# Attention values in one undivided run of eight matmuls per step, with a later wait for the reciprocals

### What is the reference?

```python
def _msa(x, w_qkv, w_proj):                      # inside stages 1 and 3
    attn = softmax(einsum('bhnd,bhmd->bhnm', q, k) / sqrt(DK))
    y = einsum('bhnm,bhmd->bhnd', attn, v)
    return y @ w_proj
...
def _L0_attn_ref(x, w_qkv, w_proj, b_proj, rel_bias_table):   # stage 2
    scores = einsum('bhqd,bhkd->bhqk', q, k) * scale + compute_bias(N, N, rel_bias_table)
    out = einsum('bhqk,bhkd->bhqd', softmax(scores), v)
    return out @ w_proj.T + b_proj
...
x = x + 0.5 * _L0_ffn_ref(_layernorm(x), ...)    # _msa and a mixture of 8 experts
x = x + _L0_attn_ref(_layernorm(x), ...)
x = x + 0.5 * _L0_ffn_ref(_layernorm(x), ...)
```

### What was edited?

The values of a step are one run of eight instructions over all 512 columns, done two steps behind in the first half of a step; the second half has none. The wait for `heads_sb` is set after the wait for `taken`. The heads' reciprocals on VectorE and the scaling on GpSimd move from 7 and 6 steps ahead of the output's step to 5 and 4.

```diff
@@ pool_between
-            if since == -6:
+            if since == -4:
                 pool_heads(pool, n, b, h)
@@
-    def pe_pv(pe, step, part_):
+    def pe_pv(pe, step):
         u, t = divmod(step, UNIT_STEPS)
-        kt, columns = t % KT, slice(part_ * HALF // 2, (part_ + 1) * HALF // 2)
-        if kt == 0:
-            columns = slice(0, HALF)
-            if step:
-                pe.wait_ge(heads_sb, step // KT)
+        kt = t % KT
         pe.wait_ge(taken, seat["exp", u, 4 * t + 3] + 1)
+        if kt == 0 and step:
+            pe.wait_ge(heads_sb, step // KT)
         for j in range(4):
-            last = pe.matmul(heads_bank[32 * j:32 * j + VC, columns],
-                             k.v[:, batch_of(u) * KT + kt, u % QUADS * 4 + j, :], probs[:, step % 3 * 4 + j, columns],
-                             start=kt == 0, stop=kt == KT - 1 and part_ == 1)
-        if part_ == 1:
-            last.then_inc(pv, 1)
-
-    def pe_values(pe, step, i):
-        if i == 0 and 2 <= step <= STEPS + 1:
-            pe_pv(pe, step - 2, 1)
-        if i == 1 and 1 <= step <= STEPS and (step - 1) % KT:
-            pe_pv(pe, step - 1, 0)
+            last = pe.matmul(heads_bank[32 * j:32 * j + VC, :], k.v[:, batch_of(u) * KT + kt, u % QUADS * 4 + j, :],
+                             probs[:, step % 3 * 4 + j, :], start=kt == 0, stop=kt == KT - 1)
+        last.then_inc(pv, 1)
@@ pe_step
-            pe_values(pe, u * UNIT_STEPS + t, i)
+            if i == 0 and u * UNIT_STEPS + t >= 2:
+                pe_pv(pe, u * UNIT_STEPS + t - 2)
@@ dve_between
-            if step == output_step(n, b, h) - 7:
+            if step == output_step(n, b, h) - 5:
                 dve_heads(dve, n, b, h)
@@ tensor's main loop
-                else:
-                    for i in range(2):
-                        pe_values(pe, step, i)
+                elif step < STEPS + 2:
+                    pe_pv(pe, step - 2)
```

### Where does the old version spend its time?

One profiled execution on the slowest core, in us unless ns is written; L12 is line 12 of the kernel. 1 busy time (PEld: TensorE's weight loads), 2 busy tenths in 40 slices (PEclk: granted clock), 3 DMA queues, 4 the chain that ended last, 5 costly groups with the idle time before them and its releaser, 6 DMA issues.

```text
span 2788.5 us, 63358 instructions
## 1 busy us (share of the span) xinstructions
PE 2426.4 (87%) x25036; PEld 947.0 (34%) x25036; DVE 1937.1 (69%) x3144; ACT 2036.4 (73%) x3822; POOL 870.1 (31%) x1101
## 2 busy tenths in 40 slices
PE   2249999998999999999999999999998998998824
PEld 1013322532432443443333333332233433433424
DVE  2438888588678578568778788888896686596000
ACT  1038888888887877678778777788887887887711
POOL 2116461451261251323432313113141043043061
PEclk9569999999998999999999999999999999999957
DMA  3423322721522633533333332301103303303314
GB/s 110 148 79 93 109 53 75 239 56 47 134 73 63 174 92 124 157 120 123 111 104 123 111 114 62 99 19 43 48 14 94 93 14 96 106 14 85 94 47 132
DMA packets 232929, 257.43 MB, mean 92 GB/s; under 512 B 24828, under 2 KB 188988, under 8 KB 227992
## 3 DMA queue, kind: packets, MB, share of 16 engines
q1 hardware_dynamic: 221368, 244.98, 29.8%
q0 software_dynamic: 11264, 8.40, 1.7%
HBM read 189.54 MB, written 76.15 MB: 95 GB/s over the span
## 4 chain that ended last, share of the span: by engine, by line
PE 61%; DVE 14%; ACT 8%; issue 6%; SPq 4%; POOL 3%; DMA 2%; another core or an unknown queue 1%; POOLq 0%; ACTq 0%; DVEq 0%
PE psum L945 21%; PE psum L866 12%; DVE maxes L1247 11%; PE psum L907 10%; ACT probs L1123 4%; PE psum L928 4%; PE psum L1071 4%; PE psum L888 2%; PE psum L987 2%; PE psum L1060 2%; ACT L1123 2%; DVE biased L1252 1%; SPq L549 1%; SPq L545 1%; DMA neg_max<-neg_parts 1%
## 5 line engine op out<-in xcount | busy, mean ns | idle before, releaser
L1123 ACT ACTIVATE probs<-psum 128x512 f32<-128x512 f32 x3072 | 1658.3, 599 | 383.6 <-PE psum L907 204.0
L1247 DVE TENSOR_REDUCE maxes<-psum 128x2 f32<-128x1024 f32 x1216 | 1435.8, 1220 | 512.5 <-PE psum L866 482.6
L945 PE MATMUL psum<-probs,v_ones 128*9 128x256 f32 (+1 forms) x11520 | 950.9, 403 | 0.1
L907 PE MATMUL psum<-q_staged,k_staged 51*128 51x512 bf16 (+1 forms) x3072 | 663.8, 386 | 136.1 <-DMA q_staged<-neg_max 63.4
L866 PE MATMUL psum<-k_staged,q_staged 48*128 48x512 bf16 x3072 | 615.5, 397 | 87.8 <-DVE maxes L1247 42.1
L1252 DVE CUSTOM_DVE_ANT_0 biased<-psum,strips 128x512 bf16<-128x512 f32 x640 | 413.0, 687 | 127.0 <-PE psum L866 110.1
L690 POOL CAST neg_parts<-neg_row_max 16x128 bf16<-16x128 f32 x96 | 26.9, 280 | 1428.9 <-ACT neg_row_max L1148 1428.9
L866 PEld LDWEIGHTS psum<-k_staged,q_staged 48*128 48x128 bf16 x3072 | 148.4, 93 | 721.3 <-issue 323.0
L907 PEld LDWEIGHTS psum<-q_staged,k_staged 51*128 51x128 bf16 (+1 forms) x3072 | 259.6, 95 | 312.7 <-ACT probs L1123 146.5
L945 PEld LDWEIGHTS psum<-probs,v_ones 128*9 128x9 f32 x11520 | 172.0, 89 | 394.0 <-issue 280.3
L928 PE MATMUL psum<-near,ident_b 64*64 64x256 bf16 (+4 forms) x3840 | 149.1, 251 | 0.0
(11 more groups left out here) (139 smaller groups left out, 1605.8 us busy)
## 6 DMA issues: line engine op xcount, KB each, us to landing
m_w<-in_w SPq DMA_DIRECT2D x240, 256.0 KB
near<-bias_near SPq DMA_DIRECT2D x16, 1920.0 KB, 9.7
q_staged<-q_parts SPq DMA_DIRECT2D x96, 192.0 KB
k_staged<-k_parts SPq DMA_DIRECT2D x96, 192.0 KB
strips<-bias_strips SPq DMA_DIRECT2D x16, 1152.0 KB, 5.2
q_parts<-p_part SPq DMA_DIRECT2D x24, 384.0 KB
k_parts<-p_part SPq DMA_DIRECT2D x24, 384.0 KB
bias_cuts<-bias_window SPq DMA_DIRECT2D x4, 1920.0 KB
```

Of the source, the lines that this page charges most:

```text
L907: mm_ = pe.matmul(bank[:, :], k.kst[p][rows_, j // 2, kt * P:(kt + 1) * P], k.qst[p][rows_, j // 2, half * HALF:(half + 1) * HALF], start= ...
L945: last = pe.matmul(heads_bank[32 * j:32 * j + VC, columns], k.v[:, batch_of(u) * KT + kt, u % QUADS * 4 + j, :], probs[:, step % 3 * 4 + j ...
L1123: act.activation(probs[:, step % 3 * 4 + e % 4, :], bank[:, :], ACT.Exp).then_inc(taken, 1)
L1247: dve.reduce_max(maxes[u % 2][:, half, 2 * i:2 * i + 2, t, chunk], slot, AX.X).then_inc(drained, 1)
```

### What were the times without the change?

| | before |
|---|---|
| median of 3 runs | 2783.82 us |
| profiled execution, its own time | 2790.29 us |
| its span | 2788.5 us |
| TensorE busy | 2426.4 us (87%) |
| ScalarE busy | 2036.4 us (73%) |
| VectorE busy | 1937.1 us (69%) |
| value matmuls (L945) | x11520, 950.9 us |
| exponentials (L1123) | x3072, 1658.3 us |
| plain row-maximum reductions (L1247) | x1216, 1435.8 us |
| chain that ended last | PE 61%, DVE 14%, ACT 8%, issue 6% |
| granted TensorE clock, mean | 0.939 |

### Did it help?

The kernel now needs 4.6% more time.

The kernel after takes 2912.69 us, the median of 8 runs (2910.86 to 2916.8), against 2785.92 us for the kernel before, run beside it (median of 8). The ratio is 1.0456, 95% interval 1.0438 to 1.0474: 127 us slower. The profiled execution took 2913.12 us, its span is 2911.3 us, and the mean granted TensorE clock is 0.952 (0.939 before).

A forecast was written before the change was run, and what follows sets the result against it. A loop through ScalarE and the three-bank ring was taken to bound steps at about 2.6 us; 97 us (plain stages) plus 76 (middle), less some 7 hidden, gave about +165 us: 2950 us, range 2850 to 3040.

The forecast's parts named there:

- TensorE's saving is not what counts: In the value matmuls, an undivided run saves TensorE 0.12 us in each of 672 steps, at most 81 us.
- A plain step of about 2.6 us, ScalarE idle for 0.4 us: Through the three-bank ring, the loop closes in each step: about 2.6 us instead of 2.18, ScalarE idle about 0.4 us.
- some 60 steps beside expert matmuls would hide the loss and bring 7 us: Of 576 steps, some 60 beside expert matmuls long enough to hide the loss; some 7 us taken off the sum.
- The total of +165 us: Whole kernel: 97 us in the plain stages plus 76 in the middle stage, less some 7 us hidden: about 165 us slower.
- 97 for the two outer stages together: Plain stages, where VectorE already holds a step to 2.36 us at times: 324 steps at 0.3 us, 97 us lost.
- 76 for the middle one: Middle stage: about 190 steps at 0.4 us each, 76 us lost.
- The mis-sized term: Loss per step away from a half's end: 0.3 us in the plain stages, 0.4 us in the middle stage.
- The steps around a half's end change little: Of every eight steps, the two around a half's end change little and were charged no loss.
- The reciprocals are off the path: The reciprocals, moved later by the change, are off the path; no time was charged for them.
- The strongest way to the other side: Work between steps lets ScalarE catch up, TensorE alone bounds, most of 81 us returns: 2725 us; faster by over 1% 0.08.

### Why the kernel became slower, and where the prediction held

**The main cause is a loop through ScalarE and the three banks, closed by the place of the values.** The second score of a step needs the bank of the third score of the step before, and so waits for that one's exponential; the values stand behind this second score, and the next third score behind the values. With the whole run between the two score pairs of a step, the time from the third score's exponential to the same exponential of the next step is 0.65 + 0.32 + 0.98 + 0.22 + 0.42 = 2.59 us: exponential and bank release, second score, values, maximum's scores, third score. Before, with half a run there (0.55 us and not 0.98), the same sum is 2.16 us, ScalarE (0.544 us per exponential) went without a pause and a plain step took 2.18 us. This is shown by moving single matmul pairs: with the maximum's pair taken out of that stretch (0.22 us) the loop fell to 2.37 us and the kernel to 2804.4 us; with the step's other maximum pair put into it as well, 2.80 us and 3044.9 us. TensorE's instructions are the same in all three. It is not the undivided form: with the values in two parts of 256 columns again, but both in the first half of a step, the kernel took 2928.5 us. And it is the length of the run there: with half of its columns left out a plain step took 2.26 us (and the kernel 2780.6 us in one execution, in which the clock was lower, 0.903, and cost some 88 us by estimate). A chain of waits that goes PE, ACT, PE, ACT (ScalarE's share from 8% to 21%) with neither engine full is what such a loop looks like.

**That TensorE's saving is not what counts: right, though it was sized too low.** The prediction took 0.12 us per step, from 2 x 0.55 to 0.98 us for the values. It is about 0.22: the second score pair is also followed by a maximum directly (0.22 us) and not by values (0.31), and steps in which the loop doesn't bind now take 1.95 us, where TensorE's own pace was 2.18. This is won in few steps only: 52 took less than 2.0 us, 18 before.

**A plain step of about 2.6 us, ScalarE idle for 0.4 us: right** in the time of a step in the loop (2.59), a little low in the idle time (0.52), because four exponentials after a pause take 2.06 us and not 2.18.

**That some 60 steps beside expert matmuls would hide the loss and bring 7 us: wrong.** Four steps with experts took 16.50 us before and 17.47 after in the most frequent case, and 16.94 and 17.52 in the other; over the 34 such groups that is 22 us of loss, where the sum took 7 off. The expert matmuls open banks of the same ring, and the exponentials of the last scores come later. The timeline after has a wait of 0.47 us ahead of the experts; in the kernel before they start 0.20 us behind the start of the same L881 transpose, without a wait:

```profile
533.30 0.38 PE L907 MATMUL psum<-q_staged,k_staged 51*128 51x512 bf16 x2
533.61 0.28 PE L881 MATMUL psum<-ident,row_max 128*16 128x128 f32 x1
534.36 2.94 PE L1048 MATMUL psum<-m_yt,m_w 128*128 128x128 f32 x24 [0.47 <-ACT probs L1111]
```

**The total of +165 us: 38 us too high, by a term at nothing and by a mis-sized one, and partly saved by luck.** Measured from the starts of the first scores, the loss is 37.9 us in the first stage, 50.1 in the second and 35.7 in the third, where the prediction had 97 for the two outer stages together and 76 for the middle one. What the sum had at nothing is TensorE's clock. Between the first and the last score it stood at the lower of its two levels, 1.2 GHz and not 2.4, for 109 us before and for 51 us after. The windows from 2100 to 2400 us (PE busy, PEld busy, DVE busy, ACT busy, POOL busy, clock, DMA share, GB/s), first before, then after, show it:

```profile
2100.00:2400.00 300.00, 277.28 (x2553) 112.50 (x2551) 210.36 (x224) 244.17 (x449) 68.72 (x96) 0.95 0.31 81
```

```profile
2100.00:2400.00 300.00, 273.00 (x1883) 90.47 (x1879) 224.87 (x254) 232.53 (x451) 75.10 (x112) 0.98 0.20 52
```

Of the 96 groups of eight steps, 83 had the same time at 1.2 GHz in both kernels, mostly none, and these lost 130 us, 1.57 us each. The other 13 had 58 us less at 1.2 GHz after, and took 6 us less in all, where 13 x 1.57 would be 20 us more. So the clock gave some 27 us back, by this estimate from one execution of each kernel; the mean clock was 0.936 to 0.945 in 20 runs of the kernel before and 0.949 to 0.954 in ten of the kernel after. Why it fell less often was not tested.

The mis-sized term is the loss per ordinary step. The prediction charged 0.3 and 0.4 us to all of them, 173 us; the steps outside the expert groups lost 101 us. The 155 steps that took 2.18 us before average 2.37 after, since 49 of them, nearly all right behind a step with 8 to 28 other matmuls, run at 1.95 us. The 29 us that the expert groups cost beyond the forecast hid part of this. The steps around a half's end change little in sum, as predicted (-3 us over all steps of remainder 0, 1 or 2 by eight, in which +65 and -68 us cancel; the other five remainders give +126).

**The reciprocals are off the path: right.** Moved alone, they leave the time at 2785.1 us against 2788.1 beside it (0.9979 to 1.0008).

**The strongest way to the other side, that TensorE alone bounds and 2725 us results, did not come.** Even with the loop shortened to 2.37 us the kernel stays 0.6% above before, as 2.37 us is still more than the 2.18 us that such a step took there. How much VectorE's reductions, which come every 1.14 us or so in a stream (nine in 10.27 us before), hold back that kernel was not tested.

### What carries over to other kernels?

When a producer feeds a consumer through a ring of few buffers, add up the cycle that goes through one buffer: consumer's time, release, and all that the producer does between this buffer's turn and the next one. A long run put into that cycle costs its whole length once the ring's slack is used, though the producer's total work falls (here 0.43 us more in the cycle made a step go from 2.18 to 2.59 us, against 0.22 us less work); what matters is where the other engine's next input stands behind it. Before merging small runs, look at whether the saving comes from fewer instructions or from fewer changes between kinds of work, and put outside the cycle what the other engine doesn't wait for next, here a maximum pair (108 us back).

### What did the runs show of the hardware?

- The number of instructions in a run of float32 value matmuls hardly mattered: sixteen of 256 columns and eight of 512 both took 0.98 us to the next start. Taken apart, with other matmuls between them, the two parts took 0.55 us each, so going over to the values once more costs about 0.12 us (an estimate, 2 x 0.55 less 0.98).
- TensorE's granted clock stayed up although it waited 0.25 us for a bank in each plain step: 0.98 to 1.00 in each 300 us window from 300 to 2700 us, like this row (PE busy, PEld busy, DVE busy, ACT busy, POOL busy, clock, DMA share, GB/s) of the kernel after:

```profile
1800.00:2100.00 300.00, 281.33 (x2328) 76.96 (x2320) 241.29 (x334) 227.83 (x451) 67.86 (x103) 0.99 0.17 46
```

With half of the values' columns left out, TensorE works less in the same stretch and the clock is lower:

```profile
1800.00:2100.00 300.00, 266.55 (x2093) 80.57 (x2086) 265.96 (x291) 252.81 (x505) 76.96 (x120) 0.94 0.13 31
```

The Trainium skill, "TensorE: Matmul & The Clock Gate", section "A second HAM failure mode: psum-queue depth-cycling", says that short stops of TensorE between groups that cycle through PSUM banks can make its clock swing. By that rule the kernel after would have lost clock as well; its trace shows none of that (0.99 in the window above, and less time at 1.2 GHz than before, 51 us against 109), while the run with columns left out, at 0.94, goes the way of the rule. The busy time of a window doesn't order its clock: 277.28 us busy went with 0.95 in the kernel before (2100 to 2400 us), 273.00 us with 0.98 in the kernel after.

- In one place where the clock of the kernel after fell to 1.2 GHz, TensorE had just stood still for 3.11 us. The values then took 1.82 us to the next start and not 0.98:

```profile
931.14 0.60 PE L907 MATMUL psum<-q_staged,k_staged 51*128 51x512 bf16 x1 [3.11 <-ACT probs L1111]
931.68 1.89 PE L942 MATMUL psum<-probs,v_ones 128*9 128x512 f32 x8
933.50 0.61 PE L866 MATMUL psum<-k_staged,q_staged 48*128 48x512 bf16 x2
```

- ScalarE started 0.41 to 0.42 us after the start of the score matmul that it waited for, whose shown duration is 0.38 us. The Trainium skill, "Perfetto Trace Analysis", section "Tensor Engine Instruction (MATMUL, LD_WEIGHTS)", says in its table of times that a matmul's end in a trace is an estimate and that its semaphore goes out once PSUM has taken the data; the 0.03 to 0.04 us behind the shown end agree with it. For a loop's sum, start to start is thus the safe measure.
